# A four-layer fused kernel: the late bias row's low part on VectorE, the constants in two transfers, and another order of steps

**Trace summary.** One profiled execution on the slowest core, in us unless ns is written; L12 is line 12 of the kernel. 1 busy time (PEld: TensorE's weight loads), 2 busy tenths in 40 slices (PEclk: granted clock), 3 DMA queues, 4 the chain that ended last, 5 costly groups with the idle time before them and its releaser, 6 DMA issues.

```text
span 168.1 us, 2848 instructions; the slowest of 8 cores (166.7 to 168.1 us)
## 1 busy us (share of the span) xinstructions
PE 151.4 (90%) x976; PEld 121.2 (72%) x976; DVE 105.2 (63%) x249; ACT 103.6 (62%) x216; POOL 110.4 (66%) x119
## 2 busy tenths in 40 slices
PE   6789969778997998699989999999999999999970
PEld 5565857566876877596868778888897888878750
DVE  6369619999989999999165562732101445474653
ACT  3759699999988688993157944146319167043311
POOL 8669959973897994579048998066947794950011
PEclk9999999999999999999999999999999999999996
DMA  4999744333243338033401573303461530000003
GB/s 130 222 297 279 214 174 138 122 125 131 63 124 125 128 117 244 20 125 125 129 2 52 198 227 151 125 0 125 134 237 45 213 125 0 2 0 4 0 0 125
DMA packets 6354, 20.14 MB, mean 120 GB/s; under 512 B 706, under 2 KB 1090, under 8 KB 6340
## 3 DMA queue, kind: packets, MB, share of 16 engines
q1 hardware_dynamic: 6340, 19.96, 36.4%
HBM read 19.43 MB, written 0.52 MB: 119 GB/s over the span
## 4 chain that ended last, share of the span: by engine, by line
PE 59%; ACT 14%; DVE 12%; DMA 8%; issue 3%; SPq 1%; POOL 1%; DVEq 0%; ACTq 0%
PE bank L335 30%; PE bank L964 10%; DMA weights_raw<-w 8%; PE bank L343 8%; PE bank L957 8%; ACT probs L523 5%; ACT probs_hi L531 2%; DVE minus_max L681 2%; DVE bn_stats L623 2%; DVE probs_lo L686 2%; ACT qT L514 2%; ACT weights_hi_lo L478 1%; DVE x L725 1%; DVE powers L784 1%; ACT kT_two_heads L508 1%
## 5 line engine op out<-in xcount | busy, mean ns | idle before, releaser
L420 POOL TENSOR_TENSOR weights_hi_lo<-weights_raw,weights_hi_lo 128x512 fp32r<-128x512 f32 x63 | 79.9, 1289 | 19.2 <-ACT weights_hi_lo L478 18.2
L335 PE MATMUL bank<-weights_hi_lo,xT_hi_lo 128*128 128x512 f32 (+1 forms) x336 | 75.5, 361 | 0.8 <-ACT weights_hi_lo L478 0.5
L335 PEld LDWEIGHTS bank<-weights_hi_lo,xT_hi_lo 128*128 128x128 f32 x336 | 54.4, 188 | 12.4 <-ACT weights_hi_lo L478 1.6
L478 ACT ACTIVATE weights_hi_lo<-weights_raw 128x512 fp32r<-128x512 f32 x57 | 33.2, 625 | 12.0 <-PE bank L957 5.1
L523 ACT ACTIVATE probs<-bank,minus_max 128x128 f32<-128x128 f32 (+1 forms) x64 | 23.1, 464 | 0.8 <-DVE minus_max L681 0.7
L764 DVE TENSOR_TENSOR hT_hi_lo<-bank,hT_hi_lo 128x512 fp32r<-128x512 f32 (+3 forms) x14 | 8.2, 594 | 21.5 <-ACT hT_hi_lo L557 20.3
L964 PE MATMUL bank<-weights_hi_lo,hT_hi_lo 128*128 128x512 f32 x72 | 19.9, 400 | 0.0
L407 POOL TENSOR_TENSOR back_rstd<-back_mean_var,minus_half 128x1 f32<-128x1 f32 x8 | 4.4, 549 | 22.4 <-DVE back_mean_var L625 20.1
L681 DVE TENSOR_REDUCE minus_max<-bank 128x2 f32<-128x512 f32 (+1 forms) x24 | 16.3, 684 | 4.1 <-PE bank L894 4.1
L957 PE MATMUL bank<-weights_hi_lo,hT_hi_lo 128*128 128x512 f32 (+1 forms) x66 | 17.4, 397 | 0.0
L557 ACT ACTIVATE hT_hi_lo<-bank 128x512 fp32r<-128x512 f32 (+2 forms) x12 | 6.5, 542 | 16.9 <-PE bank L343 10.2
(11 more groups left out here) (113 smaller groups left out, 208.8 us busy)
## 6 DMA issues: line engine op xcount, KB each, us to landing
weights_raw<-w SPq DMA_DIRECT2D x33, 512.0 KB, 3.8
weights_raw<-w SPq DMA_DIRECT2D x3, 256.0 KB, 4.0
x<-x SPq DMA_DIRECT2D x2, 256.0 KB, 4.7
late_rows<-rows SPq DMA_DIRECT2D x1, 512.0 KB, 3.6
out<-x SPq DMA_DIRECT2D x2, 256.0 KB, 2.1
constants_f<-cf SPq DMA_DIRECT2D x1, 147.5 KB, 2.8
constants_bf<-cb SPq DMA_DIRECT2D x1, 64.0 KB, 8.7
local_point<-rows SPq DMA_DIRECT2D x1, 64.0 KB, 5.8
```

Of the source, the lines that this page charges most:

```text
L335: ins = pe.matmul(bank, xT[t][:, a, k * P:(k + 1) * P], weight(name, k, b, per_pair), start=n == 0 and x == 0, stop=final and n == 3 and x ...
L420: pool.tensor_tensor(lo, full, hi.bitcast(F32), ALU.subtract).then_inc(w_lo, 1)
L478: act.activation(hi, full, ACT.Copy).then_inc(w_hi, 1)
```

**Old kernel.**

| | before |
|---|---|
| time, median of 3 (lowest to highest) | 169.55 us (169.24 to 171.93) |
| the profiled execution | 169.87 us |
| span of its slowest core (all 8: 166.7 to 168.1) | 168.1 us |
| TensorE (PE) busy | 151.4 us, 90% |
| VectorE (DVE) busy | 105.2 us, 63% |
| ScalarE (ACT) busy | 103.6 us, 62% |
| GpSimd (POOL) busy | 110.4 us, 66% |
| chain that ended last | PE 59%, ACT 14%, DVE 12%, DMA 8% |

**Reference program.**

```python
qkv = layernorm(x) @ w_qkv.T + b_qkv                     # 32 query heads, 8 key and value heads of 16
out = softmax(mask(rope(q) @ rope(k).T / 16)) @ v @ w_dense.T + b_dense      # causal
...
out = xn @ base_W.T + sum over the top 2 experts of gate * (xn @ A.T) @ B.T
...
out = approx_up @ local.T + sum_m (exp(m*log|delta| - disc[m]) * sign * approx_up) @ fuse[m].T + ffn(xn)
...
x12 = xn @ w12.T + b12;  out = (silu(x1) * x2) @ w3.T + b3
```

**Patch.**

- The low part of the late bias row (`bias.0.1`) is made by VectorE, with a semaphore of its own; GpSimd keeps only the first bias row.
- The f32 constants come in two transfers: the first 135 columns (identity, discounts, the row selector) where the whole came before, and the rotary tables and the expert numbers (156 columns) after the first weight pair. VectorE waits for the second transfer ahead of tile 0's rotations.
- The string `ORDER` is another one from end to end. It was drawn up for a kernel in which GpSimd makes the row.

```diff
 ORDER = """
-stats.0 warm.0 warm.1 bias.0 norm.0 warm.2 warm.3 warm.4 w.0 warm.5 xhi.0 w.0.1 xlo.0 bias.0.1 stats.1 warm.6
-w.1 warm.7 warm.8 evac.0 w.1.1 w.2 warm.9 warm.10 w.2.1 move.0 w.3 w.3.1 norm.1 w.4 w.4.1 xhi.1 lntr.0 warm.11
-ropek.0 w.5 warm.12 rope.0 warm.13 xlo.1 move.1 qhi.0 kv.0 warm.20 qlo.0 max.0 kkeep.0 warm.21 max.1 ropek.1
-max.2 plo.0 warm.22 w.5.1 qkeep.0 warm.23 max.3 warm.14 rope.1 kv.0.1 plo.1 qkeep.0.1 max.4 kv.0.2 kv.0.3 plo.2
-w.6 max.5 w.6.1 warm.15 evac.1 warm.16 qkeep.0.2 exp.0 q.0 exp.1 phi.0 qlo.1 q.0.1 q.0.2 qkeep.0.3 q.0.3 warm.17
...
+stats.0 norm.0 warm.0 xlo.0 warm.1 warm.2 bias.0 xhi.0 w.0 warm.3 w.0.1 move.0 warm.4 stats.1 warm.5 w.1 warm.6
+warm.7 w.1.1 w.2 w.2.1 evac.0 warm.8 bias.0.1 norm.1 warm.9 w.3 ropek.0 w.3.1 rope.0 warm.10 warm.11 xhi.1 w.4
+xlo.1 lntr.0 qlo.0 warm.12 kkeep.0 ropek.1 warm.13 qhi.0 max.0 w.4.1 w.5 w.5.1 evac.1 max.1 rope.1 warm.20 max.2
+qkeep.0 qkeep.0.1 warm.21 w.6 warm.22 qkeep.0.2 w.6.1 exp.0 max.3 warm.23 plo.0 plo.1 qkeep.0.3 exp.1 warm.14
+warm.15 kv.0 kkeep.1 max.4 kv.0.1 warm.16 phi.0 exp.2 phi.1 plo.2 w.7 warm.17 warm.18 exp.3 kv.0.2 kv.0.3 max.5
...
             sp.dma_start(X[0][:, :], xr[0]).then_inc(s_x[0], 16)
-            sp.dma_start(cf[:, :], cons_f).then_inc(s_cf, 16)
+            sp.dma_start(cf[:, 0:CF_FIRST], cons_f[:, 0:CF_FIRST]).then_inc(s_cf, 16)
             sp.dma_start(bias_raw[:, :], row_in[:, :]).then_inc(s_brow, 16)
             load(0)
+            sp.dma_start(cf[:, CF_FIRST:], cons_f[:, CF_FIRST:]).then_inc(s_tables, 16)
             sp.dma_start(X[1][:, :], xr[1]).then_inc(s_x[1], 16)
...
-                elif step == "bias":
+                elif step == "bias" and n == 0:
                     bias_rest(n)
...
-                    act.wait_ge(bias_done, 2)
+                    act.wait_ge(bias_done, 1)
+                    act.wait_ge(bias_late_done, 1)
                     act.wait_ge(kv_done[1], 1)
...
+            def bias_late():
+                raw_row, parts = bias_parts(1)
+                dve.wait_ge(bias_hi, 2)
+                dve.tensor_tensor(parts, raw_row, parts.bitcast(F32), ALU.subtract).then_inc(bias_late_done, 1)
+
...
                 dve.wait_ge(kv_taken[t], 1)
+                if t == 0:
+                    dve.wait_ge(s_tables, 16)
                 rotate(PTb[t][:, 0:KW], k_tables, t, NKV, rtmp[:, QW:]).then_inc(k_roped[t], 1)
...
             for step, i, n in STEPS:
+                if step == "bias" and n == 1:
+                    bias_late()
                 if step in mine:
                     mine[step](i, n)
...
                 if k == KT - 1:
-                    pe.wait_ge(bias_done, 2)
+                    pe.wait_ge(bias_late_done, 1)
                     bias(Ob[t][:, :], blate, 0, dense_done, t)
```

More of the change, by code:

```diff
@@ L49 @@
 LATE_AFTER = 12
+CF_FIRST = 135
 HI_ON_POOL = range(7, 13)
@@ new lines @@
+warm.7 w.1.1 w.2 w.2.1 evac.0 warm.8 bias.0.1 norm.1 warm.9 w.3 ropek.0 w.3.1 rope.0 warm.10 warm.11 xhi.1 w.4
+xlo.1 lntr.0 qlo.0 warm.12 kkeep.0 ropek.1 warm.13 qhi.0 max.0 w.4.1 w.5 w.5.1 evac.1 max.1 rope.1 warm.20 max.2
+qkeep.0 qkeep.0.1 warm.21 w.6 warm.22 qkeep.0.2 w.6.1 exp.0 max.3 warm.23 plo.0 plo.1 qkeep.0.3 exp.1 warm.14
+warm.15 kv.0 kkeep.1 max.4 kv.0.1 warm.16 phi.0 exp.2 phi.1 plo.2 w.7 warm.17 warm.18 exp.3 kv.0.2 kv.0.3 max.5
+q.0 w.7.1 phi.2 q.0.1 ctx.1 q.0.2 q.0.3 qhi.1 exp.4 phi.3 lntr.1 qlo.1 max.6 ktr.0 warm.19 w.8 kv.1 q.1 exp.5
@@ new lines @@
+plo.3 plo.4 max.7 kv.1.1 cmul.1 q.1.1 ctx.3 kv.1.2 kv.1.3 phi.4 plo.5 qtr.0 qtr.0.1 qtr.0.2 qtr.0.3 exp.6 cmul.3
+scores.0 phi.5 scores.1 max.8 ctx.5 w.8.1 q.1.2 plo.6 max.9 cmul.5 q.1.3 scores.2 qkeep.1 exp.7 phi.6 exp.8
+ktr.1 plo.7 probt.0 scores.3 probt.1 pv.0 scores.4 phi.7 max.10 ctx.7 max.11 plo.8 probt.2 clo.0 scores.5 pv.1
+qkeep.1.1 max.12 probt.3 pv.2 max.13 scores.6 cmul.7 probt.4 plo.9 plo.10 exp.9 qtr.1 scores.7 probt.5 phi.8
+exp.10 max.14 w.9 pv.3 w.9.1 w.10 bstat.0 qtr.1.1 max.15 plo.11 probt.6 w.10.1 plo.12 exp.11 chi.0 qkeep.1.2
@@ new lines @@
+back.0 plo.13 phi.9 w.11 pv.4 scores.8 xlo.0.1 pv.5 probt.7 max.16 scores.9 w.11.1 qtr.1.2 cmul.11 pv.6
+scores.10 probt.8 phi.10 max.17 exp.12 w.12 pv.7 scores.11 plo.14 qkeep.1.3 qtr.1.3 probt.9 scores.12 orders.0
+ctxtr.0 ctx.11 probt.10 plo.15 exp.13 phi.11 w.12.1 scores.13 phi.12 cen.0 exp.14 phi.13 dense.0 exp.15
+dense.0.1 xhi.0.1 dense.0.2 scores.14 phi.14 exp.16 phi.15 max.18 dense.0.3 probt.11 pv.8 exp.17 scores.15
+probt.12 route.0 exp.18 pv.9 max.19 pv.10 w.13 pv.11 probt.13 lntr.0.1 phi.16 scores.16 plo.16 hhi.0 exp.19
@@ new lines @@
+probt.14 hlo.0 scores.17 pv.12 probt.15 cmul.15 w.14 phi.17 max.20 ctx.15 moeh.0 plo.17 bstat.0.1 moeh.0.1
+exp.20 w.14.1 base.0 phi.18 cen.0.1 w.15 exp.21 moeh.0.2 scores.18 phi.19 probt.16 moeh.0.3 w.15.1 w.16 plo.18
+xhi.0.2 scores.19 base.0.1 base.0.2 pv.13 scores.20 moet.0 phi.20 max.21 base.0.3 probt.17 pv.14 pv.15 exp.22
+phi.21 back.0.1 exp.23 moed.0 probt.18 scores.21 plo.19 max.22 w.16.1 probt.19 pv.16 probt.20 xlo.0.2 lntr.0.2
+max.23 scores.22 plo.20 pv.17 pv.18 probt.21 phi.22 scores.23 w.17 pv.19 tayin.0 plo.21 tayin.0.1 tayin.0.2
@@ new lines @@
+powers.0 tayin.0.3 probt.22 plo.22 probt.23 move.1 g.0 plo.23 phi.23 ctx.19 pv.20 w.17.1 chi.1 ctx.23 g.0.1
+silu.0 tayt.0 pv.21 cmul.19 g.0.2 cmul.23 u.0 pv.22 clo.1 hlo.0.1 hhi.0.1 pv.23 bstat.1 w.18 u.0.1 cen.1 back.1
+ctxtr.1 w.18.1 g.0.3 xlo.1.1 xhi.1.1 dense.1 dense.1.1 dense.1.2 dense.1.3 tayt.0.1 tayd.0 tayd.0.1 hhi.0.2 w.19
+tayd.0.2 u.0.2 lntr.1.1 u.0.3 tayd.0.3 w.19.1 moeh.1 hmul.0 hlo.0.2 route.1 moeh.1.1 moeh.1.2 moeh.1.3 base.1
+w.20 hlo.1 w.20.1 hhi.1 w.21 w.21.1 bstat.1.1 base.1.1 back.1.1 tayd.0.4 moet.1 hlo.0.3 xlo.1.2 powers.1
@@ new lines @@
+base.1.2 base.1.3 htr.0 moed.1 w.22 tayd.0.5 cen.1.1 hlo.1.1 hmul.1 g.0.4 w.22.1 w.23 tayd.0.6 hhi.0.3 g.0.5
+w.23.1 xhi.1.2 hhi.1.1 lntr.1.2 d.0 hlo.1.2 d.0.1 d.0.2 hmul.0.1 tayin.1 g.0.6 hmul.1.1 w.24 w.24.1 silu.0.1
+silu.1 w.25 tayin.1.1 tayin.1.2 w.25.1 hlo.1.3 u.0.4 hlo.0.4 tayin.1.3 hhi.1.2 w.26 g.1 u.0.5 g.0.7 w.26.1 w.27
+g.1.1 tayt.1 g.1.2 u.1 u.1.1 tayt.1.1 w.27.1 u.0.6 tayd.1 hhi.1.3 g.1.3 u.1.2 u.1.3 tayd.1.1 tayd.1.2 g.1.4
+tayd.1.3 w.28 u.1.4 w.28.1 g.1.5 u.1.5 u.0.7 w.29 silu.1.1 tayd.1.4 hhi.0.4 w.29.1 htr.1 hmul.0.2 tayd.1.5
@@ new lines @@
+tayd.1.6 u.1.6 htr.0.1 d.0.3 g.0.8 u.1.7 u.0.8 g.1.6 hlo.0.5 g.0.9 g.1.7 hlo.1.4 w.30 u.0.9 d.1 g.0.10 silu.0.2
+hhi.0.5 w.30.1 bstat.0.2 g.0.11 g.1.8 u.0.10 w.31 hmul.1.2 hhi.1.4 g.1.9 d.0.4 w.31.1 u.0.11 d.0.5 d.0.6 d.1.1
+d.0.7 w.32 silu.1.2 back.0.2 htr.0.2 htr.1.1 d.1.2 d.1.3 cen.0.2 hlo.1.5 d.0.8 xhi.0.3 u.1.8 g.1.10 d.0.9 w.32.1
+g.1.11 hhi.1.5 u.1.9 u.1.10 u.1.11 bstat.1.2 d.1.4 d.1.5 lntr.0.3 cen.1.2 d.1.6 htr.1.2 xlo.0.3 w.33 back.1.2
+d.1.7 g.0.12 w.33.1 w.34 d.1.8 xhi.1.3 d.1.9 u.0.12 w.34.1 g.0.13 u.0.13 g.0.14 lntr.1.3 xlo.1.3 u.0.14 g.0.15
@@ L110 @@
+silu.0.3 u.1.12 move.0.1 hmul.0.3 u.0.15 g.1.12 g.1.13 g.1.14 g.1.15 htr.0.3 hhi.0.6 silu.1.3 hlo.0.6 hmul.1.3
+u.1.13 u.1.14 u.1.15 d.0.12 hlo.1.6 d.0.13 bstat.0.3 htr.1.3 hhi.1.6 d.0.14 move.1.1 cen.0.3 d.0.15 cen.1.3
+back.0.3 d.1.12 d.1.13 d.1.14 bstat.1.3 d.1.15 back.1.3
 """
@@ L230, in tables @@
             return cut(at, 32), cut(at + 32, 16), cut(at + 48, 16)
[L233 to L236, removed]
+        second_row = cf[0:BROWS, 128:129]
+        disc = cf[:, 129:129 + NORD]
+        k_tables, q_tables = tables(CF_FIRST), tables(CF_FIRST + 64)
+        iota = cf[:, CF_FIRST + 128:CF_FIRST + 128 + NE]
         identb, mask = cb[:, 0:128], cb[:, 128:256]
@@ L243, in build @@
         s_first_half = sem("s_weights_first_right_half")
+        s_tables = sem("s_rope_tables_and_iota")
         w_hi, w_lo_first, w_lo = sem("weights_hi"), sem("weights_lo_first"), sem("weights_lo")
@@ L247, in build @@
         bias_hi, bias_done = sem("bias_hi"), sem("bias_parts")
+        bias_late_done = sem("bias_late_parts")
         chain_dve, chain_pool = sem("chain_dve"), sem("chain_pool")
@@ L670, in rope @@
                     dve.wait_ge(roped[0], 1)
+                else:
+                    dve.wait_ge(s_tables, 16)
                 rotate(Ob[t][:, :], q_tables, t, NKV * QPK, rtmp[:, 0:QW]).then_inc(roped[t], 1)
@@ L1100 @@
     cos, sin = np.cos(fr), np.sin(fr)
-    cf = np.zeros((P, 295), np.float32)
+    cf = np.zeros((P, CF_FIRST + 128 + NE), np.float32)
     cf[:, 0:128] = np.eye(P)
-    for at, f in ((128, np.float32(1)), (192, np.float32(-1.0 / HD))):
+    for at, f in ((CF_FIRST, np.float32(1)), (CF_FIRST + 64, np.float32(-1.0 / HD))):
         c, s = f * cos, f * sin
@@ L1107 @@
         cf[:, at + 48:at + 64] = -cf[:, at + 32:at + 48]
-    cf[:, 256:256 + NE] = np.arange(NE)
-    cf[:, 288:294] = a["L1_attn_discount_factor"]
-    cf[1, 294] = 1
+    cf[:, CF_FIRST + 128:] = np.arange(NE)
+    cf[:, 129:129 + NORD] = a["L1_attn_discount_factor"]
+    cf[1, 128] = 1
     cb = np.zeros((P, 256), np.float32)
```

**Predicted.** Before 25 us VectorE's unbroken chain, not weight products, was taken to set the pace: about 1.4 us added, partly given back by order and slack, summed to +0.7 us, 170.3 us; range 168.4 to 172.2 us.

**After the run.** Run time went up by 0.81%.

| | before | after |
|---|---|---|
| time, median of 20 (lowest to highest) | 169.72 us (169.24 to 171.93) | 171.12 us (170.60 to 172.75) |
| ratio of after to before | | 1.0081, 95% interval 1.0059 to 1.0103 |
| the profiled execution | 169.87 us | 170.99 us |
| span of its slowest core (all 8) | 168.1 us (166.7 to 168.1) | 169.2 us (168.0 to 169.2) |

A forecast was written before the change was run, and what follows sets the result against it.

The forecast's parts named there:

- VectorE's opening chain: VectorE's unbroken work from 12.22 to 19.23 us: four low parts, tile 1's offset, tile 0's rotations; the added row lengthens it.
- its last term: Behind the first exponentials, slack takes up part of their delay of about 1 us, leaving +0.7 us in the sum.
- The row is off the path on GpSimd: GpSimd's 2.38 us for the row were worth little: VectorE took up tile 1's root only at 15.1 us.
- About 1.4 us on VectorE, the normed tile 1 at 17.0 us, the rotation's end at 20.7 us: Row's low part behind VectorE's fourth low part: about 1.4 us, moving normed tile 1 from 15.51, rotation's end from 19.23 us.
- The new order gives some of it back: Queries' high part now precedes pair 5, where rotated queries waited 1.50 us; queries near 21.3 us, first exponentials about 1 us late.
- Slack behind takes up a part of the delay: After the first exponentials, about 1 us late, TensorE's gaps until 80 us take up part; the sum is +0.7 us.
- The strongest way to no loss: New order closes more TensorE gaps from 25 to 80 us than the row costs, by about 1.5 us: 168.7 us.
- The split constants move no weight transfer by more than an issue of some 0.4 us: Constants in two transfers delay any weight transfer by at most one issue, some 0.4 us.

**Why the prediction of a small loss was right in direction, and which of its terms failed.**

The forecast was 170.3 us, 0.7 us slower, with a range of 168.4 to 172.2 us; measured were 171.12 us, 1.4 us slower. The direction came out for the reason given, the row on VectorE's opening chain; the size of the sum did not, as its last term had the wrong sign.

**The main cause: the row's low part stands in VectorE's opening chain, ahead of tile 1's offset and tile 0's rotations.** With the row given back to GpSimd, and order and constants left as changed, the kernel took 169.69 us, 0.9989 times the kernel before; as changed it took 1.0081 times. So the row on VectorE costs 1.0081 / 0.9989 = 1.0092, about 1.5 us, and the new order and the two transfers together nothing that can be measured. It is mostly the place and not the engine: with the row still on VectorE but both its parts ahead of the first full weight pair (pair 1), where the slowest core waits for the transfer, the kernel took 170.03 us, a ratio of 1.0005 (0.9969 to 1.0042). The mean span over all cores and executions was 168.6 us as changed, 167.8 us with the row there and 167.3 us with it on GpSimd, so the place explains 0.7 of 1.2 us. The other 0.5 us was left even there, where in five of eight cores the pair had landed before ScalarE was done with the row.

**The row is off the path on GpSimd: right.** The prediction put no value on the 2.38 us that GpSimd was relieved of. With the row taken off GpSimd in the old order, and the constants in two transfers, the mean span stayed at 167.4 us: taking the row away from GpSimd gained nothing that could be seen.

**About 1.4 us on VectorE, the normed tile 1 at 17.0 us, the rotation's end at 20.7 us: right, with one wait missed.** The row took 1.31 us and the normed tile came at 17.23 us, but VectorE also stood 0.43 us for ScalarE's high part of the row, which the prediction didn't count; the rotation ended at 21.03 us, and at 19.40 us with the row on GpSimd. So the insertion cost 0.43 + 1.31 = 1.74 us on the chain. At the queries' high part 1.27 us of it is left on the mean of the eight cores (20.77 us, against 19.50 with the row on GpSimd).

**The new order gives some of it back: right in kind, but not where it was placed.** The prediction expected the new order to end a wait of 1.50 us, in which the rotated queries stood for ScalarE and ScalarE for pair 5's transfer. That wait is the slowest core's. In the profiled execution before the change, ScalarE waited for that transfer in three of the eight cores (1.41, 0.77 and 0.65 us); in the other five the queries' high part starts within 0.05 us of the rotation's end. On the mean the queries stood 0.42 us before, and 0.43 us with the new order and the row on GpSimd. The lead of the new order starts ahead of the rotations: tile 1's offset is on the mean at 15.02 us with the row on GpSimd, against 15.39 before. The queries' high part was forecast near 21.3 us and started at 21.19. The first exponentials were put about 1 us late; they were 0.27 us late in the slowest cores (26.41 us, against 26.14) and 0.72 us on the mean of the eight (25.99 us, against 25.27). Without the row they come at 24.72 us: the new order brings them 0.55 us forward on the mean, 1.1 us in the slowest core. But from the first minimum of the scores to the last statistics the new order takes 138.0 us or more, where the old takes 137.6. On the mean nothing of the gain is left: the last statistics start at 162.03 us in both.

**Slack behind takes up a part of the delay: wrong, and this is the step that kept the forecast at half of the loss.** The prediction took a delay of about 1 us at the first exponentials down to 0.7 us at the end, with the TensorE gaps up to 80 us as the reason. Measured, the delay grew, on the mean from 0.72 us at the first exponentials to 1.40 us at the last statistics. The gaps absorb nothing. From 49 us to the end VectorE starts 14 normalization statistics, and on the mean of the eight cores each starts 1.39 to 1.41 us later in the changed kernel than with the row on GpSimd, in the same order of steps: the whole program is shifted as one piece. A gap on one engine between two waits on another isn't slack of the chain. In the slowest core of the changed kernel the chain that ends last runs from 25 to 33 us through ScalarE, to 41 us mostly through TensorE, and from there to 80 us mostly through VectorE, so TensorE's gaps there lie beside the chain. What makes the delay against the kernel before grow is the new order, 0.4 us (138.0 against 137.6 us, also with the row on GpSimd), and the lower clock in three cores, 0.1 us on the mean.

**The strongest way to no loss, 168.7 us, by the new order closing gaps: it did not come.** Even without the row the new order reached 169.69 us, since its lead at the first scores, 0.45 us on the mean, was gone at the end.

**The split constants move no weight transfer by more than an issue of some 0.4 us: about right.** The issues of pairs 1 and 2 start 0.46 to 0.48 us later in every core, as one issue more of 0.43 us stands ahead of them. In the old order the first minimum is on the mean at 24.47 us with the two transfers, 24.45 before: no cost is seen.

The clock doesn't explain the loss. In the profiled execution three of the eight cores (3, 5 and 7) show a lower granted clock for a few microseconds; their spans were 169.2, 169.1 and 168.1 us, and those of the five others 168.0 to 168.8 us. From the first minimum to the last statistics these three take 138.3 us and the others 138.0 to 138.1 us, so a fall cost such a core about 0.3 us. But of the 20 timed executions of the changed kernel 8 have no core with a mean granted clock below 0.99, and their median is 171.18 us. The core with the deepest fall was the second shortest. Its rows and those of a core without a fall (window, then busy us of PE, PEld, DVE, ACT and POOL, granted clock, DMA share, GB/s):

```profile
core 7: us, PE busy (x) PEld busy (x) DVE busy (x) ACT busy (x) POOL busy (x), PEclk, DMA share, GB/s
28.00:32.00 4.00, 2.42 (x23) 1.89 (x22) 3.10 (x6) 3.96 (x13) 3.92 (x5) 1.00 0.35 124
32.00:36.00 4.00, 3.79 (x30) 3.46 (x31) 3.09 (x7) 4.00 (x12) 3.46 (x5) 0.57 0.42 152
...
core 1: us, PE busy (x) PEld busy (x) DVE busy (x) ACT busy (x) POOL busy (x), PEclk, DMA share, GB/s
28.00:32.00 4.00, 2.59 (x27) 2.12 (x26) 3.07 (x6) 3.96 (x13) 3.92 (x4) 1.00 0.44 131
32.00:36.00 4.00, 2.69 (x33) 2.15 (x32) 3.63 (x7) 4.00 (x13) 3.84 (x5) 1.00 0.49 132
```

A granted clock of 0.57 means that most of the window was at the lower of the two levels, 1.2 GHz; in the 4 us before it TensorE had been busy 2.42 us at full clock (2.59 us in the core without a fall). It is busy longer at the lower clock (3.79 us, not 2.69), but ScalarE is busy all 4 us in either core.

What stays open: which step of the new order loses the 0.4 us. With the row on GpSimd, tile 1's statistics at 147 us still lead those before the change by 0.62 us on the mean and the next ones, at 159 us, by 0.01 us, while tile 0's at 137 us trail by 0.66 us; no run took that stretch apart. The ratio of 1.0027 with the row on VectorE in the old order stays open too: the spans of the cores and the profile show no loss there.

**What to carry to other kernels.**

Before moving work from one engine to another, look at what the receiving engine does at that place in its program: a chain that runs without a break from the first weights to the first scores has no room for 1.3 us, while a wait for a transfer a few microseconds earlier took most of it in the slowest core. Look at such a wait in every core before counting on it: here it was there in some cores and not in others. An order of steps drawn up for one assignment of work doesn't hold for another; move the step's place together with its engine. And don't credit a delay with slack because TensorE shows gaps: compare two runs of the same order at three or four instructions along the way, and if the shift stays constant there is none.

**What the runs showed of the hardware.**

In these traces a subtraction of VectorE with both operands in SBUF and an instruction of GpSimd that reads SBUF hold each other up. The row took 1.31 us in the changed kernel and 1.20 us with both its parts put ahead of pair 1. Put behind the low part of tile 0's queries, where the kernel took 170.58 us, it started 0.04 us behind a GpSimd low part and took 2.31 us. That low part, begun at 21.56 us, was done when the next began at 22.80; the row ended at 23.91 us, 1.11 us after that; and GpSimd's next low part, begun at 22.80, took 2.27 us, where one takes 1.27 us otherwise. These times fit with each waiting for the other in turn. In the run with the row ahead of pair 1, GpSimd's root of a 128x1 column took 2.66 us, from 11.73 to 14.39 us, while VectorE made the row and pair 1's two low parts (11.57 to 13.97 us); the same instruction took 0.55 us in the changed kernel. The wait shows as a longer instruction and not as idle time, so the engine looks busy and no releaser is named.

The Trainium skill, "SBUF — State Buffer", section "Who interferes with whom", says that a VectorE instruction with two SBUF inputs contends with a GpSimd instruction that reads SBUF, that the port pair they share is an exclusive lock, and that the order of issue decides which of them blocks. The trace agrees for the row put behind the queries' low part: 2.31 against 1.31 us for the row, 2.27 against 1.27 us for GpSimd's next low part. The root's 2.66 us is more than a wait for the one instruction ahead of it, and no run here shows why.
